# q stacked by head for one score matmul a head, with two heads on the two halves of a PSUM bank

## What was changed

For each head q_all holds 112 rows: q_hi, q_lo, q_hi (32 each) and the 16 negated maxima. kb holds k_hi, k_hi, k_lo and the selector. `score_for_max` does one matmul a head of 96 rows, 128 queries by 64 keys, with k_lo q_hi now in it. `score` does one matmul a head of 112 rows, with 64 keys as its columns and 512 queries streaming; an even head writes PSUM partitions 0 to 63 and an odd head 64 to 127. `place_queries` issues 12 transfers of 32 rows a half where it issued 6 of 64 rows. The spread copies 2048 elements on 16 partitions where it copied 1024. Two memsets ahead of the loop go.

```diff
-Q_MOVES = 16 * 12
+Q_MOVES = 16 * 6 * HPC
+STACK = 3 * DK + HEADS
...
-        q_hilo = sb("q_hilo", [P, PAIRS, GT], F16)
-        q_max = sb("q_max", [P, PAIRS, GT], F16)
+        q_all = sb("q_all", [P, HEADS, GT], F16)
...
-        kb_hi2 = sb("kb_hi", [P, 2, PAIRS, P], F16)
-        kb_lo2 = sb("kb_lo", [P, 2, PAIRS, P], F16)
+        kb2 = sb("kb", [P, 2, HEADS, KEYS], F16)
...
-                for dst, row, src in ((q_hilo, 0, qT_hi), (q_hilo, 64, qT_lo), (q_max, 0, qT_hi)):
-                    for j in range(2):
-                        sp.dma_start(dst[row:row + 64, 4 * n + j:4 * n + j + 3:2, :],
-                                     src[64 * j:64 * j + 64, 2 * n:2 * n + 2, :]).then_inc(q_placed, 16)
+                for row, src in ((0, qT_hi), (DK, qT_lo), (2 * DK, qT_hi)):
+                    for j in range(HPC):
+                        sp.dma_start(q_all[row:row + DK, 8 * n + j:8 * n + j + HPC + 1:HPC, :],
+                                     src[j * DK:(j + 1) * DK, 2 * n:2 * n + 2, :]).then_inc(q_placed, 16)
...
-                for dst, row, src in ((kb_hi[bank], 0, kT_hi), (kb_hi[bank], 64, kT_hi), (kb_lo[bank], 0, kT_lo)):
+                for row, src in ((0, kT_hi), (DK, kT_hi), (2 * DK, kT_lo)):
                     for j in range(HPC):
-                        row_j = row + j % 2 * DK
-                        sp.dma_start(dst[row_j:row_j + DK, j // 2:PAIRS:2, j % 2 * KEYS:(j % 2 + 1) * KEYS],
+                        sp.dma_start(kb[bank][row:row + DK, j:HEADS:HPC, :],
                                      src[j * DK:(j + 1) * DK, :, bass.ts(b, KEYS)]).then_inc(kb_ready, 16)
...
-                for p in range(PAIRS):
-                    last = pe.matmul(ps_score[:, t % 2, p * P:(p + 1) * P], q_hilo[:, p, t * P:(t + 1) * P],
-                                     kb_hi[bank][:, p, :], start=True, stop=True)
+                for h in range(HEADS):
+                    last = pe.matmul(ps_score[:, t % 2, h * KEYS:(h + 1) * KEYS],
+                                     q_all[0:3 * DK, h, t * P:(t + 1) * P], kb[bank][0:3 * DK, h, :],
+                                     start=True, stop=True)
...
-                    p = 2 * c + j
-                    dst = ps_score[:, c % 2, j * GT:(j + 1) * GT]
-                    pe.matmul(dst, kb_hi[bank][:, p, :], q_hilo[:, p, :], start=True, stop=False)
-                    last = pe.matmul(dst, kb_lo[bank][:, p, :], q_max[:, p, :], start=False, stop=True)
+                    for e in range(2):
+                        h = 4 * c + 2 * j + e
+                        last = pe.matmul(ps_score[e * KEYS:(e + 1) * KEYS, c % 2, j * GT:(j + 1) * GT],
+                                         kb[bank][0:STACK, h, :], q_all[0:STACK, h, :], start=True, stop=True)
...
-                V.tensor_copy(q_max[64:64 + HEADS, 2 * c:2 * c + 2, :],
-                              nmaxT[:, :].unsqueeze(1).broadcast_to([HEADS, 2, GT])).then_inc(max_spread, 1)
+                V.tensor_copy(q_all[3 * DK:STACK, 4 * c:4 * c + 4, :],
+                              nmaxT[:, :].unsqueeze(1).broadcast_to([HEADS, 4, GT])).then_inc(max_spread, 1)
```

More of the change, by code:

```diff
@@ L133, in build @@
         v_all = sb("v_all", [P, B, D], F16)
-        kb_hi2 = sb("kb_hi", [P, 2, PAIRS, P], F16)
-        kb_lo2 = sb("kb_lo", [P, 2, PAIRS, P], F16)
+        kb2 = sb("kb", [P, 2, HEADS, KEYS], F16)
         vb_hi2 = sb("vb_hi", [P, 2, PAIRS, VW], F16)
         vb_lo2 = sb("vb_lo", [P, 2, PAIRS, VW], F16)
-        kb_hi, kb_lo, vb_hi, vb_lo = ([block_[:, bank, :, :] for bank in range(2)]
-                                      for block_ in (kb_hi2, kb_lo2, vb_hi2, vb_lo2))
+        kb, vb_hi, vb_lo = ([block_[:, bank, :, :] for bank in range(2)] for block_ in (kb2, vb_hi2, vb_lo2))
         ident = sb("ident", [P, P], F32)
@@ L253, in _ @@
                 sp.sem_inc(out_stored[slot], 16)
-            sp.wait_ge(zeroed, 6)
+            sp.wait_ge(zeroed, 4)
             def transpose_xn(g, slot):
@@ L552, in _ @@
             pe.wait_ge(kv32_ready, C + B // 2)
-            pe.wait_ge(zeroed, 6)
+            pe.wait_ge(zeroed, 4)
             project_q(1, 0, 1, 0)
@@ L1152, in _ @@
             gp.memset(identb[:, :], 0.0).then_inc(masks_zeroed, 1)
-            gp.memset(kb_lo2[:, :, :, :], 0.0).then_inc(masks_zeroed, 1)
+            gp.memset(kb2[:, :, :, :], 0.0).then_inc(masks_zeroed, 1)
             pool.wait_ge(masks_zeroed, 3)
@@ L1158, in _ @@
             for bank in range(2):
[L1159 to L1164, removed]
+                gp.affine_select(out=kb[bank], in_=kb[bank], compare_op=ALU.not_equal, fill=16.0, base=-3 * DK,
+                                 pattern=[[-1, HEADS], [0, KEYS]], channel_multiplier=1).then_inc(masks_ready, 1)
+            for block_ in (vb_lo2, vb_hi2):
                 gp.memset(block_[:, :, :, :], 0.0).then_inc(zeroed, 1)
-            pool.wait_ge(zeroed, 4)
+            pool.wait_ge(zeroed, 2)
             gp.memset(vb_hi2[0:KEYS, :, :, DK:DK + 1], 1.0).then_inc(zeroed, 1)
             gp.memset(vb_hi2[KEYS:P, :, :, 2 * DK + 1:VW], 1.0).then_inc(zeroed, 1)
-            pool.wait_ge(zeroed, 6)
+            pool.wait_ge(zeroed, 4)
             pool.wait_ge(half_ready, 1)
```

## What the kernel has to compute

```python
# x (8, 1024, 512), ctx (8, 64, 256), 16 heads of 32, all float32
h = layernorm(x)
q, k, v = split_heads(h @ Wq + bq), split_heads(ctx @ Wk + bk), split_heads(ctx @ Wv + bv)
attn = softmax(q @ k.T / sqrt(32))                  # 1024 queries by 64 keys, for each batch and head
x = x + tanh(g_xattn) * (merge_heads(attn @ v) @ Wo + bo)
h = layernorm(x)
s = max(act_scale, 1e-5)
h = clip(round(h / s), -127, 127) * s
out = x + tanh(g_ffn) * (h @ (ternary_weight - 1).T + bias)
```

## The kernel as it stood

| what | value |
|---|---|
| time, median of three | 686.86 us |
| the profiled execution's own time | 685.64 us |
| its span | 683.5 us |
| TensorE matmul busy | 589.9 us (86%) |
| VectorE busy | 505.1 us (74%) |
| GpSimd busy | 428.9 us (63%) |
| ScalarE busy | 399.9 us (59%) |
| chain that ended last | GpSimd 23%, VectorE 22%, TensorE 21%, issue 19%, ScalarE 9%, SyncE's queue 4% |
| maximum scores (L394), 512 matmuls | 40.0 us busy |
| scores (L416 and L417), 256 matmuls | 48.5 us + 48.5 us busy |
| spread of the maxima (L863) | 64 copies; the spacing of steps, from the first (74.4 us) to the last step's, is 37.2 us |

### Its profile

The page is one execution under the profiler, slowest core; times in us unless marked ns, Lnnn a source line. Parts: engine busy times, 40 slices in busy tenths (PEclk is TensorE's granted clock), DMA queues, the critical chain, the costliest instruction groups (busy, mean ns, idle before and its releaser), DMA issues.

```text
span 683.5 us, 12610 instructions
## 1 busy us (share of the span) xinstructions
PE 589.9 (86%) x4459; PEld 315.2 (46%) x4488; DVE 505.1 (74%) x1083; ACT 399.9 (59%) x617; POOL 428.9 (63%) x346
## 2 busy tenths in 40 slices
PE   5474849999999989899999989999999999999494
PEld 2132335554546454555545454545455554545251
DVE  4742787787878768787878778878888786858464
ACT  3555526566585837475766748474756566372631
POOL 8753343958667674939486765849393957364563
PEclk9777979999999999999999999999999999999898
DMA  8578836566867575786946684767857684435004
GB/s 297 179 164 172 232 107 136 124 211 146 229 129 237 108 218 123 164 205 138 254 109 212 142 237 93 210 144 184 193 134 223 145 191 103 151 83 165 16 16 153
DMA packets 170732, 110.66 MB, mean 162 GB/s; under 512 B 135856, under 2 KB 161968, under 8 KB 164656
## 3 DMA queue, kind: packets, MB, share of 16 engines
q1 hardware_dynamic: 170672, 109.88, 63.0%
HBM read 39.07 MB, written 16.78 MB: 82 GB/s over the span
## 4 chain that ended last, share of the span: by engine, by line
POOL 23%; DVE 22%; PE 21%; issue 19%; ACT 9%; SPq 4%; POOLq 0%; DMA 0%; DVEq 0%; ACTq 0%
PE ps_proj L362 14%; POOL pT_lo L1115 7%; POOL res L1126 4%; DVE res L883 4%; POOL yq L1111 3%; DVE res L847 3%; ACT pT_hi L654 3%; POOL xn_hilo L1104 3%; DVE nmax L841 2%; PE ps_score L394 2%; POOL res L1122 2%; DVE attT_lo L899 2%; POOL rstd L1095 2%; PE ps_tr L447 2%; DVE q_max L863 2%
## 5 line engine op out<-in xcount | busy, mean ns | idle before, releaser
L362 PE MATMUL ps_proj<-xnT,wq_hi 128*128 128x512 f16 x512 | 156.4, 388 | 11.6 <-DMA xnT<-xn_hilo 11.6
L1115 POOL TENSOR_TENSOR pT_lo<-p,pT_hi 128x1024 f16<-128x1024 f32 x48 | 101.5, 2129 | 38.7 <-ACT pT_hi L654 38.6
L616 ACT ACTIVATE attT_hi<-ps_tr 128x512 f16<-128x512 f32 x64 | 38.0, 597 | 145.5 <-PE ps_tr L447 145.5
L1104 POOL TENSOR_TENSOR xn_hilo<-xn,xn_hilo 128x512 f16<-128x512 f32 x64 | 74.5, 1174 | 54.0 <-ACT xn_hilo L616 54.0
L362 PE MATMUL ps_proj<-wo_hi,attT_hi 128*128 128x512 f16 x256 | 97.2, 380 | 4.8 <-DVE attT_lo L899 4.7
L362 PE MATMUL ps_proj<-xnT,wq_lo 128*128 128x512 f16 x256 | 99.0, 387 | 0.0
L1100 POOL TENSOR_TENSOR rstd<-ve,half 128x2 f32<-128x2 f32 x32 | 22.4, 701 | 121.3 <-DVE ve L858 121.3
L362 PE MATMUL ps_proj<-wo_hi,attT_lo 128*128 128x512 f16 x256 | 97.0, 379 | 0.0
L362 PE MATMUL ps_proj<-wo_lo,attT_hi 128*128 128x512 f16 x256 | 97.0, 379 | 0.0
L841 DVE TENSOR_REDUCE nmax<-ps_score 128x16 bf16<-128x1024 f32 x64 | 77.7, 1216 | 13.8 <-PE ps_score L394 13.8
L1126 POOL TENSOR_TENSOR res<-res,bias_b 128x512 f32<-128x512 f32 x64 | 79.4, 1273 | 11.1 <-DVE pT_lo L824 11.1
(11 more groups left out here) (94 smaller groups left out, 1247.9 us busy)
## 6 DMA issues: line engine op xcount, KB each, us to landing
x_in<-in_x SPq DMA_DIRECT2D x16, 1024.0 KB, 6.9
res<-in_x SPq DMA_DIRECT2D x16, 1024.0 KB, 5.7
out_x<-res SPq DMA_DIRECT2D x15, 1024.0 KB, 4.8
q_hilo<-qT_hi SPq DMA_DIRECT2D x64, 128.0 KB, 2.4
q_hilo<-qT_lo SPq DMA_DIRECT2D x64, 128.0 KB, 2.4
q_max<-qT_hi SPq DMA_DIRECT2D x64, 128.0 KB, 2.4
y<-in_L_xattn_Wq SPq DMA_DIRECT2D x1, 1024.0 KB, 11.2
pT_hi<-in_L_ffn_ternary_weight SPq DMA_DIRECT2D x1, 1024.0 KB, 16.8
```

The costliest lines, as they stand in the source:

```text
L362: last = pe.matmul(dst, lhsT, rhs, start=k0 and n == 0, stop=k1 and n == len(pairs) - 1)
L1104: gp.tensor_tensor(xn_hilo[:, t, 1, :], xn[:, t % 2, :], xn_hilo[:, t, 0, :], ALU.subtract).then_inc(xn_split, 1)
L1115: gp.tensor_tensor(pT_lo[:, 2 * c:2 * c + 2, :].rearrange("p a n -> p (a n)"), p32[:, c % 2, :], pT_hi[:, 2 * c:2 * c + 2, :].rearrange("p ...
```

## Forecast, written ahead of the run

No engine alone bounds a step; doubled q issues on SyncE delay the maximum scores. 687 + 53 (loop) + 8 (ahead of it) - 3 (scores) = 745 us, less 9 us won back: 736 us, range 700 to 754 us.

## Measured

Change in run time: +10.3%.

The changed kernel takes 758.06 us, the median of four runs (753.49 to 759.46), against 686.49 us before. The ratio is 1.103, with a 95% interval of 1.098 to 1.108. The profiled execution is the fastest of the four, 753.49 us, and spans 751.4 us. The time lies above the forecast 700 to 754 us.

What follows compares the result with a forecast made beforehand.

Steps and rivals of the forecast that it cites:

- The price of a usual issue: On SyncE's queue, each q transfer costs 0.65 us to issue, counted per transfer and not per byte.
- The rival: On SyncE, issues with half the descriptors take about half the time, leaving 683 us; chance of faster by over 0.2%: 0.08.
- The path from the placement to the maximum scores: In each step, 12 issues a half delay the last q to 330.7, so the first maximum scores start 3.5 us later.
- the landing of the last q: In a placement, the last q issue begins at 328.3 and lands 2.4 us on; the first maximum scores need it.
- the sum over the loop: Over the loop's steps: 53 us added for 15 placements, 3 us off for scores, 9 us off for steps winning back.
- 53 us for 3.5 us a placement: In the loop, maximum scores and what follows on TensorE start 3.5 us later in each of 15 placements: 53 us.
- 3 us for paired scores net of the longer copy of the maxima: In the loop, the first score group's 0.4 us less 0.27 us for the spread: some 0.2 us a step gained.
- 9 us "for steps that win part of the wait back elsewhere": In the loop, 9 us taken off the 745 us sum because some steps recover part of the wait.
- The 8 us ahead of the loop: The one placement ahead of the loop adds up to 7.8 us, entered in the sum as 8 us.
- The longer copy of the maxima: In the spread of the maxima, the copy doubles from 1024 elements in 0.41 us and costs 0.27 us a step.
- The paired scores run side by side: On TensorE, two heads' score matmuls on separate column halves may run side by side, 1.7 us less a step.

## Review

### Why the prediction was right in direction and cause, and missed in size

**The main cause is the number of transfers that SyncE issues, 12 a half instead of 6.** The kernel before with nothing changed but each 64-row transfer of q cut into two of 32 rows took 759.04 us, as the whole change does (758.06 us). The prediction named this cause.

**The price of a usual issue was right.** It was taken as 0.65 us a transfer whatever its size; the trace has 2.51 to 2.54 us for four transfers of 64 KB. The rival, that half the descriptors issue in half the time, fell.

**The path from the placement to the maximum scores was right, its length short.** The prediction held the scores back by the landing of the last q, which is where 11 of 14 placements in the changed kernel have them, 1.5 us behind the end of the last issue. It had them start 18.7 us behind the start of a placement, 3.5 us later than before. In the trace it was 18.8 to 20.3 us, 20.3 us in one step (338.69 to 359.01) and 19.2 us in the next (380.71 to 399.91). Part of the excess is that some issues are long, which a single price leaves out: by itself an issue takes 0.60 us in the median and 1.67 us at most, and one transpose of yq took 2.20 us against 1.29 us. With only the transfers behind that transpose doubled, the last q issue therefore ended later than the 3.9 us of six usual issues, the scores waited 1.3 us a time, not 0.4 us, and the kernel took 705.09 us. What makes an issue long stays open.

**The step that failed is the sum over the loop.** It had 53 us for 3.5 us a placement, took off 3 us for paired scores net of the longer copy of the maxima, and 9 us "for steps that win part of the wait back elsewhere": 41 us, where the loop lost 59.6 us. From a placement's start to its maximum scores, 14 of the 15 placements took 63 us longer in all, 3.6 to 5.2 us each and 7.6 us in the last, where 3.5 us each gives 49 us. No row carried the 9 us; the steps gained 3 us elsewhere. The 3 us for the scores and the copy did not come, as told below. The 8 us ahead of the loop were right, with 7.2 us. These figures are those of the fastest of the four runs; the median is 4.6 us above it.

**A waiter was left out.** The prediction had the second transpose of yq, which makes yqT for the feed-forward, issue later, and never asked who waits for it. The third group of feed-forward matmuls does. By the prediction, twice as many transfers ahead of that transpose alone cost what they cost behind it. Behind it they gave 705.09 us and ahead of it 754.42 us; these matmuls waited for yqT for 43.9 us in 14 steps, and the scores started 2.4 to 6.0 us behind the end of the last q issue, so its landing held none of them. Behind a wait of 3.55 us the granted clock averaged 0.57, between 1.2 and 2.4 GHz, and four matmuls took 1.87 us instead of 1.03. This route and the landing of q run beside each other: with the transpose issued four transfers earlier in the changed kernel, the wait moved to the maximum scores (38.6 us) and the time was 761.95 us. The two do not add to each other. That the route left out was about as long as the one counted was luck.

**The longer copy of the maxima was priced too low.** The prediction charged 0.27 us a step for it, and netted it against the paired scores to the gain of 3 us. Doubled alone in the kernel before, the copy made 713.36 us of 686.11 us, 1.8 us a step. The copies themselves add 1.07 us a step. The rest comes from instructions that now meet those of the other engine. Small VectorE instructions fall inside GpSimd's 2.1 us subtractions and end only when these do: a 128x4 instruction went from 0.36 to 0.99 us in the mean, one of 128x2 from 0.22 to 1.69 us. GpSimd's `rstd` instruction in turn went from 1.02 to 1.99 us beside a VectorE subtraction. The rounding of y, GpSimd's clip and its bias additions follow later, the last by 1.8 us. The Trainium skill, page "SBUF — State Buffer", section "Who interferes with whom", says that VectorE's fast two-port modes, which `tensor_scalar` can enter, and GpSimd hold a shared port pair exclusively for a whole instruction, so that the later one blocks fully. The trace agrees: the blocked instructions ended at 320.10 and 325.30 us, GpSimd's at 320.07 and 325.28 us; the mode they ran in no trace shows. In the changed kernel this cost lies mostly in the shadow of the issues: with the doubled copy alone the scores start 16.9 us behind the placement's start, and the issues hold them until 18.8 us or later. With six transfers a half, each writing one head's q to both heads of a pair, it showed, as 708.47 us instead of 686.35 us.

**The paired scores run side by side, as supposed.** Eight matmuls of 512 columns and 64 output rows took 1.15 us of the array, against 1.73 us at full height. The Trainium skill, page "TensorEngine Tiling (Array Packing)", section "Theoretical Speedup", gives up to 2x for two column tiles; the trace shows 1.5x over this group of eight, and less over one that took 1.28 us. That this hardly moves the end was right too: the changed kernel with six transfers a half (708.47 us) is 5 us ahead of the kernel before with the doubled copy (713.36 us). That is what pairing, the 64-column maximum scores and the two missing memsets brought together; they were not taken apart.

### What to carry to other kernels

Count the transfers, not only their bytes: here each placement between two SBUF buffers took 0.64 us of its issuing queue at 128 KB and at 64 KB alike, and 24 of them a step, with the transpose between them, held the scores back until a step took 41 us. Some issues take longer, up to 1.67 us, and a sum by the usual price falls short by them. When a queue gets longer, list everything that stands behind the added entries and who waits for each of it; six issues cost 68 us ahead of a transpose and 19 us behind it. A small instruction that moves in time can fall into another engine's long one and cost more of its engine's time than the work that moved it.

### What the runs showed of the hardware that I had not expected

- A VectorE `tensor_scalar` of 128x4 elements took 0.36 us in the mean before and 0.99 us when a delay of about 1 us placed it under GpSimd's subtraction of 2.1 us.
- The same delay made the two engines meet once more: VectorE's `pT_lo` subtraction went from 1.24 to 1.63 us in the mean and GpSimd's `rstd` instruction of 128x4 elements from 1.09 to 1.82 us; whether a shared port explains this one was not tried.
- An idle stretch of TensorE of 3.55 us was followed by matmuls at an average granted clock of 0.57, one of 2.55 us by matmuls at 1.00.
- The issue of a transfer between two SBUF buffers took 0.60 us in the median, with 64 KB, and up to 1.67 us; what makes one long was not found.
